# Output stores of the tail issued by GpSimd instead of SyncE, in a gated cross-attention and mixture-of-experts block

## The edit

GpSimd, after its last scatter, waits for each group and issues its store; SyncE waits for the same counts only in order to issue the loads of groups 4 to 7. Sizes, order and semaphores of the stores are the same.

```diff
@@ SyncE
             for n in range(4):
                 load_sum(1, n)
-            for n in range(GROUPS - 1):
+            for n in range(GROUPS - 4):
                 sp.wait_ge(rows_done, J * n + J)
-                sp.dma_start(out_groups[n], rows_all[:, n * J:n * J + J, :]).then_inc(out_stored, 16)
-                if n + 4 < GROUPS:
-                    load_sum(0, n + 4)
-                    load_sum(1, n + 4)
-            for j in range(J):
-                sp.wait_ge(rows_done, TILES - J + j + 1)
-                sp.dma_start(out_groups[GROUPS - 1][:, j, :], rows_all[:, TILES - J + j, :]).then_inc(out_stored, 16)
+                load_sum(0, n + 4)
+                load_sum(1, n + 4)
             sp.wait_ge(out_stored, 16 * (GROUPS - 1 + J))
@@ GpSimd, behind the loop of scatters and gathers
+            for n in range(GROUPS - 1):
+                pool.wait_ge(rows_done, J * n + J)
+                pool.dma_start(out_groups[n], rows_all[:, n * J:n * J + J, :]).then_inc(out_stored, 16)
+            for j in range(J):
+                pool.wait_ge(rows_done, TILES - J + j + 1)
+                pool.dma_start(out_groups[GROUPS - 1][:, j, :], rows_all[:, TILES - J + j, :]).then_inc(out_stored, 16)
```

## The program it belongs to

```python
x = x + tanh(g_xattn) * attention(layernorm(x), ctx, ctx)     # sigmoid scores
h = layernorm(x)
scores = sigmoid(h @ gate_w.T)                 # 4 of 32 experts for each token, 128 places in each
for e in range(32):                            # relu2(v) = max(v, 0) ** 2
    ye[e] = relu2(h[tokens_of(e)] @ up[e].T) @ down[e].T
routed = sum over the 4 experts of a token of weight * ye
shared = relu2(h @ shared_up.T) @ shared_down.T
x = x + tanh(g_ffn) * (routed + shared)
```

## Where the time went without the edit

| | |
|---|---|
| time, median of 3 runs (lowest, highest) | 279.95 us (278.34, 280.69) |
| the profiled execution: its time, its span | 275.19 us, 273.5 us |
| busy share of the span: TensorE, VectorE, ScalarE, GpSimd | 87%, 69%, 47%, 50% |
| DMA in all | 57.52 MB, mean 210 GB/s |
| DMA from 240 to 273.5 us | 11.39 MB, mean 340 GB/s, all in the hardware queue |
| the last scatter issued by GpSimd | 233.39 us |
| stores of groups 0 to 6, issue to landing, median | 7.7 us |
| the four stores of group 7, issue to landing, median | 2.4 us |

### Profiler output for the unedited kernel

One profiled execution on the slowest core, in us unless ns is written; L12 is line 12 of the kernel. 1 busy time (PEld: TensorE's weight loads), 2 busy tenths in 40 slices (PEclk: granted clock), 3 DMA queues, 4 the chain that ended last, 5 costly groups with the idle time before them and its releaser, 6 DMA issues.

```text
span 273.5 us, 4809 instructions
## 1 busy us (share of the span) xinstructions
PE 236.8 (87%) x1513; PEld 181.5 (66%) x1513; DVE 188.8 (69%) x764; ACT 129.2 (47%) x231; POOL 137.5 (50%) x188
## 2 busy tenths in 40 slices
PE   0697899999999999959699999999999988998900
PEld 0454566566665668747578878878888767886800
DVE  3257579889898879763786668585777684119874
ACT  1797374857758347654432441442441422546200
POOL 4326781734634415007288778888878767200000
PEclk9999999999999999977999999999999999999965
DMA  6999366887949606263267877887779765799995
GB/s 186 389 410 306 113 221 198 273 276 276 300 125 291 240 2 228 99 242 92 66 156 159 167 164 164 165 188 179 167 165 191 156 122 58 172 417 286 405 400 202
DMA packets 32120, 57.52 MB, mean 210 GB/s; under 512 B 3296, under 2 KB 20448, under 8 KB 32096
## 3 DMA queue, kind: packets, MB, share of 16 engines
q1 hardware_dynamic: 25952, 48.31, 52.9%
q0 software_dynamic: 6144, 8.92, 19.5%
HBM read 35.18 MB, written 22.04 MB: 209 GB/s over the span
## 4 chain that ended last, share of the span: by engine, by line
PE 44%; DMA 18%; POOL 14%; issue 11%; DVE 8%; ACT 2%; SPq 1%; DVEq 1%; POOLq 0%
PE psum L662 12%; PE psum L674 11%; DMA sum<-y_e,tok_id 10%; POOL sum L479 7%; POOL rows L472 6%; PE psum L694 5%; PE psum L778 5%; PE psum L769 4%; DMA ct<-sum 4%; PE psum L685 3%; DVE rows_all L1112 3%; DMA q<-sum 2%; DMA gin<-gates 2%; PE psum L813 1%; PE psum L806 1%
## 5 line engine op out<-in xcount | busy, mean ns | idle before, releaser
L778 PE MATMUL psum<-sdT,hT 128*128 128x256 f32 x256 | 60.9, 391 | 2.3 <-ACT hT L563 1.3
L479 POOL DMA_INDIRECT sum<-y_e,tok_id x32 | 52.4, 1636 | 17.9 <-issue 8.4
L778 PEld LDWEIGHTS psum<-sdT,hT 128*128 128x128 f32 x256 | 48.9, 196 | 9.5 <-ACT hT L563 1.8
L769 PE MATMUL psum<-xs,su 128*128 128x512 f32 x192 | 51.1, 409 | 0.0
L662 PE MATMUL psum<-c,q 64*128 64x256 f32 x256 | 37.8, 417 | 9.4 <-ACT q L507 9.4
L472 POOL DMA_INDIRECT rows<-tok_rows,tok_id x32 | 32.5, 1014 | 25.5 <-DVE tok_id L1032 16.0
L769 PEld LDWEIGHTS psum<-xs,su 128*128 128x128 f32 x192 | 34.8, 189 | 6.9
L515 ACT ACTIVATE sig_all<-psum 128x1024 f32<-128x1024 f32 x32 | 32.7, 1023 | 12.5 <-PE psum L662 11.5
L577 ACT ACTIVATE xt_all<-psum,tg 128x256 f32<-128x256 f32 x32 | 15.2, 475 | 49.5 <-PE psum L778 49.5
L558 ACT ACTIVATE relu_h<-psum 128x512 f32<-128x512 f32 x32 | 19.1, 598 | 38.1 <-PE psum L769 37.2
L662 PEld LDWEIGHTS psum<-c,q 64*128 64x128 f32 x256 | 23.4, 194 | 19.3 <-issue 17.3
(11 more groups left out here) (101 smaller groups left out, 328.0 us busy)
## 6 DMA issues: line engine op xcount, KB each, us to landing
sum<-zeros SPq DMA_DIRECT2D x16, 512.0 KB, 6.5
ct<-expert_w SPq DMA_DIRECT2D x32, 256.0 KB, 3.3
tok_rows<-rows SPq DMA_DIRECT2D x8, 576.0 KB, 3.3
ct<-ctx_cols SPq DMA_DIRECT2D x8, 512.0 KB, 6.3
rows_all<-x SPq DMA_DIRECT2D x7, 512.0 KB, 6.8
c<-ctx_rows SPq DMA_DIRECT2D x7, 512.0 KB, 5.3
out<-rows_all SPq DMA_DIRECT2D x7, 512.0 KB, 7.7
c<-sum SPq DMA_DIRECT2D x4, 512.0 KB, 6.3
```

The costliest lines, as they stand in the source:

```text
L479: pool.indirect_dma_start(sums[sum_of(e)], bass.IndirectOffsetOnAxis(ap=tok_id[:, e:e + 1], axis=0), y_e[e % RING][:, :], None, compute_op ...
L769: last = nc.tensor.matmul(bank[c % 2][:, :], su2[a][:, dc, c * P:c * P + P], rows_part, start=(i == 0), stop=(i == 3 * DC - 1))
L778: last = nc.tensor.matmul(bank[2 + j % 2][:, 0:D], hT[:, c, j * P:j * P + P], sdT[:, c, :], start=(c == 0), stop=(c == HC - 1))
```

## Expected

The tail was taken as bound in turn by the DMA queue and VectorE's adds. Issue costs of 2.7 + 0.9 us less 1.3 us from earlier loads gave 2.3 us slower, rounded to 2: 282 us, range 279 to 286.5.

## Timing with the edit

Run time went up by 1.5%.

| | before | after |
|---|---|---|
| time, median of 20 runs each (lowest, highest) | 277.12 us (274.67, 281.02) | 280.74 us (279.01, 286.31) |
| ratio, 95% interval | | 1.0148 (1.0114 to 1.0182) |
| the profiled execution: its time, its span | 275.19 us, 273.5 us | 282.14 us, 280.4 us |

The kernel is slower by 1.5%; on 277.12 us the ratio is 4.1 us (3.2 to 5.0). Part of the 6.9 us between the two profiled spans lies ahead of the change: the last scatter took 6.64 us to land before and 8.41 us after, and nothing was changed up to there. So stretches of the tail are compared, each inside its own execution.

What follows compares the result with a forecast made beforehand.

Steps and rivals of the forecast that it cites:

- four stores: Tail's end, group 7: four 128-row stores take GpSimd 5.2 us to issue, 2.7 us more than SyncE's.
- the store of group 6: Tail's end: GpSimd issues this 512-row store 0.9 to 4.8 us slower than SyncE's 0.37 us; 0.9 taken.
- the loads: Tail: loads freed from stores in SyncE's queue land earlier; at most 1.9 us of VectorE's waiting goes, 1.3 us counted.
- The failed step: Program end: span ends 2.0 us after SyncE's last issue; the same was assumed for GpSimd, nothing added for its drain.
- Price of an issue: GpSimd's stores at the end: 1.29 us per 128 rows, read from a gather; 1.29 to 5.2 us for 512 rows.
- The forecast's own way to the other side: Tail: a plain store costs GpSimd only about 0.6 us and earlier loads give their whole 1.9 us, ending at 278 us.

## Looking back

### Why the time was forecast about right, and for the wrong reasons

The forecast was 282 us, 2 us or 0.7% above before, in a range of 279 to 286.5 us; measured was 280.74 us, 1.5% above before. The direction holds and the time lies in the range, but none of its three terms came out (four stores, the store of group 6, the loads), and the largest cost was not in the sum. That the time came so close is luck in part: the forecast started from 279.95 us, the median of three runs, and 20 runs of the same kernel have 277.12 us. It also gave a slowdown of over 1%, which came, a chance of 0.42, and 0.50 to a change within 1%.

**The main cause, which the forecast missed: the drain of GpSimd at the end of the program.** Before the engines meet at the end, GpSimd drains, and that ended 2.7 to 3.3 us behind the landing of its last transfer in all six executions that were profiled: with all stores on SyncE 2.7 us behind the last scatter, with all stores on GpSimd 3.1 us behind the last store. Before, this was over at 242.7 us of 273.5 us and cost nothing. After, all stores had landed at 277.1 us and the program ended at 280.4 us: 3.3 us instead of 0.4 us, 2.9 us more, by the trace, of the measured 4.1 us. With GpSimd issuing only the very last tile of 128 KB, and SyncE all other stores, the kernel still took 1.0116 of before (1.0037 to 1.0195). With GpSimd issuing the six groups 0 to 5, and SyncE the last two, it took 1.0022 (0.9976 to 1.0069). An additional store of SyncE behind all others cost 1.7 us in the trace of the kernel before, and nothing in that of the changed kernel, where it fitted under the drain. The failed step is the one that let the span end a landing behind GpSimd's last issue, as it did with SyncE. It put nothing for the drain. The row that would have told was there: GpSimd's DRAIN in the trace of before, 9.53 us long, begun at its last scatter.

**Price of an issue: too high by far.** The forecast took 1.29 us for each store of 128 rows, from gathers with an index for each row, and at least 1.29 us for a store of 512 rows: 3.6 us more than SyncE's issues in all. A plain store held GpSimd 0.55 us for 128 rows and 0.75 us for 512 rows. The last five stores took 2.91 us to issue, SyncE's 2.85 us. This term is 0.1 us. The forecast's own way to the other side had this price about right (0.6 us for each store), but set a gain from earlier loads beside it.

**Earlier loads: the wrong sign.** The forecast gave back 1.3 us, since loads would no longer stand behind stores in SyncE's queue. VectorE waited 2.95 us for loads instead of 1.88 us, and its adds took 25.61 us instead of 24.76 us. In two other profiled executions in which SyncE stored the first groups they took 24.5 and 25.0 us, so the 0.85 us is not far beyond what executions differ by. The DMA engines were full: from 254 to 262 us they moved 407 GB/s before, 417 GB/s after. The trace shows what came between the loads: after the change, four loads of groups 5 and 6 landed at 258.77, 261.31, 263.83 and 266.37 us, 2.5 us apart, and at 417 GB/s that is the time of two transfers of 512 KB, as of a load and a store in turn. Before, the two loads of a group landed 1.2 to 1.4 us apart, with 2.5 to 2.6 us only from one group to the next, as in one queue the loads of group 7 stood ahead of the stores of groups 4 and 5. No run tested this by itself. The Trainium skill's page "DMA: Bandwidth & Descriptors" (Queues, rings and completion order) says that each DMA engine goes round-robin between the queues that have work; the trace agrees, with a load every 2.5 us beside the stores, and a load of group 7 that took 11.60 us to land instead of 10.31 us. The same page (Issuing engines are not separate DMA queues) says that issuing from several engines saves only the time of the sequencer; here that was the 0.39 us of a store's issue ahead of a load, and no gain in time is seen from it.

**Last add to the last landing: 0.9 us, not in the sum.** 4.1 us instead of 3.2 us; 4.0 us in the changed kernel with the extra store; 3.2 to 3.3 us wherever SyncE issued all or most of the last stores. Most of it is the landing of the very last store of 128 KB: 2.7 us behind the start of its issue by GpSimd, 2.0 us with SyncE. GpSimd also took up the store of group 6 only 0.28 us behind VectorE's add, SyncE 0.03 us. Why a store of GpSimd lands later stays open.

The forecast 2.3 us was thus 3.6 us of issue that wasn't there, less 1.3 us of gain that wasn't there; the measured 4.1 us is, by the trace, 2.9 us of drain, 0.9 us of landing and 0.85 us of VectorE's waiting, 4.65 us.

### What to carry to other kernels

Before you give an idle engine work at the end of a program, look at how that engine closes the program: here GpSimd's DRAIN reached some 3 us past the landing of its last transfer, so that transfer should have landed that much ahead of the end, and the engine whose drain took 7 ns, SyncE here, should issue the last ones. A second queue did not speed up the loads here, as the DMA engines moved 407 GB/s already; it changed the order in which loads and stores landed. And a price read from an indirect transfer (1.29 us) was not that of a plain one (0.55 us for 128 rows).

### What the runs showed that was not expected

GpSimd's DRAIN goes by the landing of its last transfer and not by the issue: it ended 2.7 us behind the landing (7.8 us behind the end of the last issue) in the kernel before, with scatters alone; 3.1 us (5.3 us) with all stores on GpSimd; 3.3 us (5.4 us) with the very last tile alone; and 2.9 us (7.7 us) with groups 0 to 5, whose last store took 5.5 us to land among the loads. The first figure differs by 0.6 us, the second by 2.5 us. Whether it would be shorter if GpSimd itself waited for its stores first was not tried. The same stores moved in fewer and larger packets from GpSimd. The queues on the page of before, with queue, packets, MB and share of the 16 engines:

```profile
q1 hardware_dynamic: 25952, 48.31, 52.9%
q0 software_dynamic: 6144, 8.92, 19.5%
```

and after:

```profile
q1 hardware_dynamic: 21680, 44.11, 47.6%
q0 software_dynamic: 7344, 13.11, 23.0%
```

About 4.2 MB left the hardware queue with 4,272 packets and came back in the software queue as 1,200, 3.5 KB each on average instead of 1 KB. That didn't make them faster at the end: the last four tiles landed 3.0 us behind their issue (median), with SyncE 2.4 us.
